# A graph network layer on one core: the order of the prologue, and the reload of x, the output bias and the pair sums of the epilogue

## What was changed

In the prologue the clears are issued only once the last piece of x and the ten weight transfers have landed. `in_bin` moves from the region of the index chunks to that of `parts`; `in_bins` no longer waits for the cast of src, and that of the src columns waits for `in_bins`. VectorE forms the biases after the one-hots; ranks 0 and 1 are taken at quads 8 and 11, rank 2 behind the loop in banks 1 to 3, rank 3 behind the bias products. Products go through four banks in place of two. In the epilogue x is reloaded behind the loads of the first three quads of the accumulators; the output bias is split into three bf16 rows and added by a product with ones, where VectorE had added it to all of x; GpSimd's pair sum of quad q waits for the total of quad q - 1. The diff, cut in its context:

```diff
@@ -112,13 +113,14 @@
-        region3 = sb("region3", [P, max(2 * G * CE, T * BINS * CAP, T * NPE * BINS // 2)])
+        region3 = sb("region3", [P, max(2 * G * CE, T * BINS * CAP)])
         chunk_i = region3[:, 0:2 * G * CE].bitcast(i32).rearrange("p (k g e) -> p k g e", k=2, g=G)
-        in_bin = region3[:, 0:T * NPE * BINS // 2].bitcast(bf16).rearrange("p (t n b) -> p t n b", t=T, b=BINS)
         place = region3[:, 0:T * BINS * CAP].bitcast(bf16).rearrange("p (h t n) -> p h t n", h=2, t=T)
...
-        parts = sb("parts", [P, 4, EB, 3, F], bf16)
+        region8 = sb("region8", [P, max(4 * EB * 3 * F, T * NPE * BINS)], bf16)
+        parts = region8[:, 0:4 * EB * 3 * F].rearrange("p (h b k f) -> p h b k f", h=4, b=EB, k=3)
+        in_bin = region8[:, 0:T * NPE * BINS].rearrange("p (t n b) -> p t n b", t=T, b=BINS)
         region4 = sb("region4", [P, max(NB * F, SLOTS * JT * PC // 2, 6 * T * F + 2 * T * F)])
@@ -430,6 +432,8 @@
+        RANK_BANKS = (4, 4, 1, 4)
         def both(eng, value_of, hybrid, general):
@@ -461,6 +465,8 @@
             load_nodes(3)
+            sp.wait_ge(s_xs[3], 16)
+            sp.wait_ge(s_w, 16 * 10)
             sp.wait_ge(s_zero, 1)
@@ -508,6 +514,17 @@
                 store_parts(q)
+            def load_accs(q):
+                b = quad(q)
+                for a in range(ACCS):
+                    sp.dma_start(acc_sb[:, q % 4, a, 0:len(b) * F].rearrange("p (b f) -> p b f", f=F),
+                                 acc[a][0:N, :].rearrange("(p b) f -> p b f", b=NB)[:, b[0]:b[-1] + 1, :]).then_inc(s_ald[q % 4], 16)
+            def load_first():
+                for q in range(EARLY):
+                    load_accs(q)
+                reload_nodes()
@@ -533,8 +550,8 @@
                 sp.wait_ge(s_dense, sums_until(NPE + SLOTS - 2, 1))
-                reload_nodes()
                 after_scatters(sp, pool_until(NCH))
+                load_first()
@@ -552,21 +569,18 @@
                 sp.wait_ge(s_xg, NCH)
-                reload_nodes()
                 for a in range(ACCS):
                     sp.wait_ge(s_scat[a], 16 * NCH * len(range(a, T, ACCS)))
+                load_first()
...
-            for q in range(NQ):
-                b = quad(q)
+            for q in range(EARLY, NQ):
                 if q >= 4:
                     sp.wait_ge(s_add, q - 3)
-                for a in range(ACCS):
-                    sp.dma_start(acc_sb[:, q % 4, a, 0:len(b) * F].rearrange("p (b f) -> p b f", f=F),
-                                 acc[a][0:N, :].rearrange("(p b) f -> p b f", b=NB)[:, b[0]:b[-1] + 1, :]).then_inc(s_ald[q % 4], 16)
+                load_accs(q)
@@ -583,6 +597,7 @@
             pool.wait_ge(s_cols, 16)
+            pool.wait_ge(s_inbin, T)
             nc.gpsimd.tensor_copy(src_col[:, :, :], src_int).then_inc(s_col, 1)
@@ -645,6 +660,8 @@
                     pool.wait_ge(s_ald[h], 16 * ACCS * (q // 4 + 1))
+                    if q >= 1:
+                        pool.wait_ge(s_add, q)
                     nc.gpsimd.tensor_tensor(acc_sb[:, h, ACCS - 2, 0:n], acc_sb[:, h, ACCS - 2, 0:n], acc_sb[:, h, ACCS - 1, 0:n], ALU.add).then_inc(s_pair, 1)
@@ -853,20 +870,24 @@
-            def bias_rows():
-                dve.wait_ge(s_bias, 1)
-                V.tensor_tensor(bo2_row[:, :], ps[7][:, 2 * F:3 * F], bo2_row[:, :], ALU.add)
-                link(V.tensor_tensor(bf2_row[:, :], ps[7][:, F:2 * F], bf2_row[:, :], ALU.add))
-                link(V.tensor_copy(bf2_hi[:, :], bf2_row[:, :]))
-                link(V.tensor_tensor(bf2_rest[:, :], bf2_row[:, :], bf2_hi[:, :], ALU.subtract))
+            def split(row):
+                link(V.tensor_copy(bf2_hi[:, :], row[:, :]))
+                link(V.tensor_tensor(bf2_rest[:, :], row[:, :], bf2_hi[:, :], ALU.subtract))
                 link(V.tensor_copy(bf2_mid[:, :], bf2_rest[:, :]))
...
                     last = V.scalar_tensor_tensor(bf2_parts[:, t, :], bf2_rest[:, :], is_row[:, 2:3], bf2_sum[:, :], ALU.mult, ALU.add)
-                last.then_inc(s_biasr, 1)
+                return last
+            def bias_rows():
+                dve.wait_ge(s_bias, 1)
+                V.tensor_tensor(bo2_row[:, :], ps[7][:, 2 * F:3 * F], bo2_row[:, :], ALU.add)
+                link(V.tensor_tensor(bf2_row[:, :], ps[7][:, F:2 * F], bf2_row[:, :], ALU.add))
+                split(bf2_row).then_inc(s_biasr, 1)
@@ -875,7 +896,7 @@
                 dve.wait_ge(s_xw, q + 1)
-                V.tensor_tensor(xw[:, b[0]:b[-1] + 1, :], ps[q % 2][:, 0:len(b) * F].rearrange("p (b f) -> p b f", f=F),
+                V.tensor_tensor(xw[:, b[0]:b[-1] + 1, :], ps[q % 4][:, 0:len(b) * F].rearrange("p (b f) -> p b f", f=F),
                                 rstd[:, b[0]:b[-1] + 1].unsqueeze(2).to_broadcast([P, len(b), F]), ALU.mult).then_inc(s_scaled, 1)
@@ -923,7 +944,6 @@
-                dve.wait_ge(s_src16, 1)
                 for t in range(T):
@@ -931,9 +951,10 @@
                 n = BANK_QCS * BINS
+                counts = ps_all[:, RANK_BANKS[t]:RANK_BANKS[t] + 3, 0:n]
                 dve.wait_ge(s_rkps, t + 1)
-                link(V.tensor_tensor(ps_all[:, 4:7, 0:n], ps_all[:, 4:7, 0:n], in_bin[:, t, :, :].rearrange("p (s n) b -> p s (n b)", s=3), ALU.mult))
-                V.tensor_reduce(rank[:, t, :].rearrange("p (s n) -> p s n", s=3), ps_all[:, 4:7, 0:n].rearrange("p s (n b) -> p s n b", b=BINS),
+                link(V.tensor_tensor(counts, counts, in_bin[:, t, :, :].rearrange("p (s n) b -> p s (n b)", s=3), ALU.mult))
+                V.tensor_reduce(rank[:, t, :].rearrange("p (s n) -> p s n", s=3), counts.rearrange("p s (n b) -> p s n b", b=BINS),
                                 AX.X, ALU.add).then_inc(s_rank, 1)
@@ -952,17 +973,19 @@
             diagonals()
-            biases()
             bins()
...
             in_bins()
-            for t in range(T):
-                ranks(t)
-            most()
+            biases()
+            ranks(0)
+            ranks(1)
             variances()
+            ranks(2)
             bias_rows()
+            ranks(3)
             dve.wait_ge(s_std, 1)
             link(V.reciprocal(rstd[:, :], variance[:, :]))
+            most()
             for q in range(NQ + 1):
@@ -1130,9 +1153,7 @@
-            dve.wait_ge(s_last, 16)
-            V.tensor_tensor(xs[:, :, :], xs[:, :, :], bo2_row[:, :].unsqueeze(1).to_broadcast([P, NB, F]), ALU.add).then_inc(s_res, 1)
-            dve.wait_ge(s_res, 1)
+            split(bo2_row).then_inc(s_bo2, 1)
@@ -1163,6 +1184,8 @@
                 dve.wait_ge(s_o2, q + 1)
+                if q == 0:
+                    dve.wait_ge(s_last, 16)
                 if q >= 2:
@@ -1184,7 +1207,6 @@
-            RANKS_AT = (10, 12, 13)
@@ -1210,10 +1232,10 @@
                 pe.wait_ge(s_hT, q + 1)
-                if q >= 2:
-                    pe.wait_ge(s_scaled, q - 1)
+                if q >= 4:
+                    pe.wait_ge(s_scaled, q - 3)
                 for j, b in enumerate(quad(q)):
-                    ins = MM(ps[q % 2][:, j * F:(j + 1) * F], hT[:, b * P:(b + 1) * P], w_in[:, :], start=True, stop=True)
+                    ins = MM(ps[q % 4][:, j * F:(j + 1) * F], hT[:, b * P:(b + 1) * P], w_in[:, :], start=True, stop=True)
                 ins.then_inc(s_xw, 1)
@@ -1226,6 +1248,7 @@
                 pe.wait_ge(s_shift, 1)
+                pe.wait_ge(s_var, 1)
                 MM(ps[7][:, F:2 * F], bf1_less_ln2[:, :], w_f2[:, :], start=True, stop=True)
@@ -1234,11 +1257,17 @@
                     pe.wait_ge(s_base, 2)
+                elif t == 1:
+                    pe.wait_ge(s_rank, 1)
+                elif t == 2:
+                    pe.wait_ge(s_xT, NQ)
+                    pe.wait_ge(s_hT, NQ)
+                    pe.wait_ge(s_square, NQ)
                 else:
-                    pe.wait_ge(s_rank, t)
+                    pe.wait_ge(s_rank, 2)
                 for s in range(3):
                     for b in range(t + 1):
-                        ins = MM(ps[4 + s][:, 0:BANK_QCS * BINS], ones_bf[:, :] if b < t else later_bf[:, :],
+                        ins = MM(ps[RANK_BANKS[t] + s][:, 0:BANK_QCS * BINS], ones_bf[:, :] if b < t else later_bf[:, :],
                                  in_bin[:, b, s * BANK_QCS:(s + 1) * BANK_QCS, :].rearrange("p n b -> p (n b)"), start=(b == 0), stop=(b == t))
@@ -1253,16 +1282,20 @@
                     bases()
-                if q == 6:
-                    bias_products()
-                if q in RANKS_AT:
-                    ranks(RANKS_AT.index(q))
+                if q == 8:
+                    ranks(0)
+                if q == 11:
+                    ranks(1)
+            ranks(2)
+            bias_products()
             product(0)
-            product(1)
-            ranks(T - 1)
+            ranks(3)
+            pe.wait_ge(s_rank, 3)
+            for q in range(1, 4):
+                product(q)
             pe.wait_ge(s_rmax, 1)
```

(14 more changed lines are left out.)

## The program it belongs to

```python
h = relu(layernorm(x))                        # x: 6250 nodes x 128
y = h @ W_in
W_ij = (softplus(edge_attr @ W_f1 + b_f1) - log 2) @ W_f2 + b_f2   # 200000 edges x 20 -> 128
msg = y[dst] * (W_ij * edge_weight)           # dst is sorted
out = segment_sum(msg, src, 6250)             # src is random
x = x + (softplus(out @ W_o1 + b_o1) - log 2) @ W_o2 + b_o2
```

## Where the time went without the edit

| | |
|---|---|
| median of three runs | 2346.69 us |
| the profiled execution, its own time | 2347.22 us |
| its span | 2345.4 us |
| TensorE / VectorE / ScalarE / GpSimd busy | 93% / 79% / 76% / 79% |
| mean granted TensorE clock | 0.976 |
| first window load issued (prologue ends) | 93.3 us |
| last scatter issued | 2253.67 us |
| last quad's output store issued | 2338.07 us |

### One profiled run, no edit

One profiled execution on the slowest core, in us unless ns is written; L12 is line 12 of the kernel. 1 busy time (PEld: TensorE's weight loads), 2 busy tenths in 40 slices (PEclk: granted clock), 3 DMA queues, 4 the chain that ended last, 5 costly groups with the idle time before them and its releaser, 6 DMA issues.

```text
span 2345.4 us, 56553 instructions
## 1 busy us (share of the span) xinstructions
PE 2170.7 (93%) x16953; PEld 1364.1 (58%) x16953; DVE 1848.2 (79%) x3897; ACT 1788.5 (76%) x4171; POOL 1850.0 (79%) x1182
## 2 busy tenths in 40 slices
PE   7599999999999999999999999999999999999945
PEld 4466566666656656666666666656666665666613
DVE  5678788878888888888878887887888878887758
ACT  4588888888888788888878888888888888788803
POOL 1488888888888888888888888888888888888852
PEclk9799999999999999999999999999999999999968
DMA  9465655666565666666556666566565666666564
GB/s 356 125 98 91 92 91 90 91 92 91 89 91 92 89 92 90 92 89 93 89 90 92 90 91 91 91 90 91 91 91 89 91 91 90 92 90 90 78 181 167
DMA packets 350174, 239.83 MB, mean 102 GB/s; under 512 B 89295, under 2 KB 337551, under 8 KB 349539
## 3 DMA queue, kind: packets, MB, share of 16 engines
q0 software_dynamic: 164000, 77.47, 34.6%
q1 hardware_dynamic: 184651, 158.26, 25.2%
q10 hardware_dynamic: 1212, 0.42, 0.1%
HBM read 139.86 MB, written 96.12 MB: 101 GB/s over the span
## 4 chain that ended last, share of the span: by engine, by line
PE 35%; DMA 32%; POOL 13%; issue 13%; DVE 3%; ACT 3%; POOLq 0%; ACTq 0%; SPq 0%; DVEq 0%
DMA acc<-region,target 30%; POOL acc L598 13%; PE ps L1308 10%; PE ps L1327 8%; PE ps L1287 6%; PE ps L1294 4%; PE ps L1274 2%; PE ps L1363 2%; PE ps L1282 2%; ACT region L741 1%; DMA w_f<-in_L_gnn_W_f_dram 1%; PE ps L1241 0%; ACT region L765 0%; DVE region L1153 0%; POOL parts L591 0%
## 5 line engine op out<-in xcount | busy, mean ns | idle before, releaser
L598 POOL DMA_INDIRECT acc<-region,target x1132 | 1802.9, 1593 | 361.5 <-issue 256.4
L1308 PE MATMUL ps<-region 128*128 128x386 bf16 x3024 | 650.5, 336 | 67.1 <-ACT region L741 65.7
L741 ACT ACTIVATE region<-ps 128x386 bf16<-128x386 f32 x756 | 372.6, 493 | 209.8 <-PE ps L1308 202.5
L1327 PE MATMUL ps<-region 64*128 64x448 bf16 x4536 | 497.4, 352 | 9.5 <-DVE region L1036 9.5
L1308 PEld LDWEIGHTS ps<-region 128*128 128x128 bf16 x3024 | 253.5, 97 | 368.0 <-issue 138.2
L997 DVE SCALAR_TENSOR_TENSOR region<-ps,bf_negative,region 128x512 f32<-128x512 f32 x391 | 292.7, 749 | 190.3 <-ACT region L727 185.2
L765 ACT ACTIVATE region<-ps,cut_col 128x128 f32<-128x128 f32 x1564 | 440.3, 363 | 0.7 <-PE ps L1363 0.7
L1287 PE MATMUL ps<-w_f,region 128*128 128x128 f32 x3128 | 438.6, 284 | 0.0
L1287 PEld LDWEIGHTS ps<-w_f,region 128*128 128x128 f32 x3128 | 384.3, 194 | 0.0
L723 ACT ACTIVATE region<-ps,bf 128x512 f32<-128x512 f32 x391 | 268.9, 688 | 74.9 <-PE ps L1274 72.2
L1294 PEld LDWEIGHTS ps<-region 128*128 128x128 f32 x2264 | 294.1, 191 | 27.5 <-DVE region L997 6.2
(11 more groups left out here) (133 smaller groups left out, 1630.8 us busy)
## 6 DMA issues: line engine op xcount, KB each, us to landing
dst_b<-dst_rows SPq DMA_DIRECT2D x391, 128.0 KB
src_b<-src_rows SPq DMA_DIRECT2D x283, 128.0 KB
acc<-region,target POOLq DMA_INDIRECT x1132
attrT<-in_edge_attr_dram SPq DMA_DIRECT2D x782, 20.0 KB
acc<-region SPq DMA_DIRECT2D x20, 640.0 KB, 18.6
xwin<-xw_parts SPq DMA_DIRECT2D x391, 31.5 KB
region<-acc SPq DMA_DIRECT2D x48, 256.0 KB, 4.9
xw_parts<-parts SPq DMA_DIRECT2D x12, 384.0 KB, 2.3
```

What stands on the lines that cost most here:

```text
L598: nc.gpsimd.indirect_dma_start(out=acc[a], out_offset=bass.IndirectOffsetOnAxis(ap=target[:, slot, t:t + 1], axis=0), in_=summed[:, slot, ...
L741: nc.scalar.activation(binned[:, h, j, :], binned_ps[:, 0:PC], ACT.Copy).then_inc(s_binned, 1)
L1308: ins = MM(binned_ps[:, 0:PC], place[:, h % 2, t, j * P:(j + 1) * P], payload_high[:, h % 2, t, :], start=(t == 0), stop=(t == T - 1))
L1327: ins = MM(ps[6 + r][:, 0:NL], binned[rows, slot, j, part * F:(part + 1) * F], in_node[rows, sums_until(kk, i) % 2, slot, :], start=(d == ...
```

## Measured

The edit saved 0.76% of the run time.

| | before | after |
|---|---|---|
| median of four runs, us | 2346.85 (2345.57 to 2349.32) | 2329.11 (2327.22 to 2329.62) |
| ratio, 95% interval | | 0.9924 [0.9912, 0.9935] |
| span of the profiled execution, us | 2345.4 | 2327.0 |
| TensorE / VectorE / ScalarE / GpSimd busy | 93% / 79% / 76% / 79% | 93% / 79% / 77% / 80% |
| first part store issued | 71.89 | 65.91 |

The kernel is 17.7 us faster. (Before, the first window load is issued at 93.96 us, not at 93.3 as the table ahead of the prediction has it.) From the first window load to the last scatter both kernels take 2159.7 us, so the edge loop has no part in it. The spans of the two profiled executions differ by 18.4 us: 4.5 before the loop and 13.9 behind it (91.7 against 77.8 us from the last scatter to the end).

The account below looks back on a forecast made before the run. The edge loop was taken as untouched, SyncE's row-store wait as limiting the prologue and VectorE as pacing the later epilogue. Gains of 9 + 2 + 9 = 20 us from 2346.7 gave 2327 us, in 2320 to 2336.

Parts of the forecast that it names:

- The step: Epilogue: GpSimd's pair sum, released by the total, falls beside operations reading PSUM, which it did not slow; 1.4 us on eight quads.
- The prologue: Before the edge loop: biases behind the bins free VectorE earlier; first part store at 63 instead of 71.89; gain about 9 us.
- The start of the epilogue: Without x's reload the scatters land 6 to 7 us sooner, most is given back; gain 2 us.
- x's lateness: Start of the epilogue: x lies in the queue ahead of quad 3's sums, about 8 us; fourth add near 2284.
- The pace: Epilogue quads, 4.95 us each, VectorE setting the pace: 1.4 us saved on eight quads, less something; gain 9 us.
- TensorE's slow clock: Epilogue: a deduction of unstated size, together with the added bias product, from 1.4 us on eight quads.
- The other direction: Strongest way to slower: late part stores, x's full cost and the old pace, about 2357 us; slower given 0.03.
- part stores past 72 us: Prologue, a term of the slower case: the late clears push the part stores past 72, +4 us.
- x at its full price of 8 us: Start of the epilogue, a term of the slower case: x ahead of quad 3 costs its full 8 us.
- an old pace through TensorE: Epilogue, a term of the slower case: TensorE at half clock keeps the old pace, 4.95 us a quad.

## Looking back

### Why the prediction was right in its time and partly wrong in its terms

The prediction gave 2327 us in a range of 2320 to 2336; 2329.1 was measured. It summed three gains: 9 us in the prologue, 2 at the start of the epilogue, 9 from a quicker pace behind it. They measured 4.5, 5.0 and 8.9 us in the profiled spans. The errors of the first two go opposite ways, and for the most part they cancel, so that the total came within about 2 us is in part luck.

**The main cause.** The largest part of the gain is that GpSimd's sum of accumulators 2 and 3 now waits for VectorE's total of the quad before. Before the change the two ran side by side, both adding from SBUF to SBUF, and the total took 2.16 us instead of 0.69. Now it takes 0.69, and a quad takes 3.55 us instead of 4.95. With this one wait taken out again and all else kept, the total was back at 2.07 us, the quad at 4.93, and the kernel took 2335.4 us, 6.3 above 2329.1. The step was right: VectorE set the pace, and the sum was moved beside an operation that reads one input from PSUM, which kept its 1.05 us. The Trainium skill, SBUF — State Buffer, section "Who interferes with whom", states that a VectorE instruction with two SBUF inputs contends with a GpSimd instruction that reads SBUF, and that one with at most one SBUF input, outside the 2-port modes, does not. The trace agrees, with 2.16 against 0.69 us for the first kind and 1.05 against 1.05 for the second.

**The prologue: mis-sized, 9 us forecast, 4.5 measured.** That moving the biases behind the one-hots frees VectorE from its 9 us wait for the weights was right, and more came of it than forecast: the first scaling stood at 52.8 us instead of 67.5. Beyond the 9 us, VectorE's waits for the rank products fell from 9.9 to 1.6 us, where 3 us less had been forecast, and two instructions beside GpSimd's casts became longer by 2.8 us together (from 0.61 to 2.18 and from 0.28 to 1.50). Which part of the new order shortened the waits for the rank products was not tried. That SyncE would then be the limit, since it must see the row stores land behind the late clears, was right too. The size of this was the miss: the first part store was put at 63 us and came at 65.91, as the weights landed at 23.5 us and the clears could only then go out; and from that store to the first window load it took 23.5 us, not the 22.1 of before, for the first four stores went out together and the first landed after 5.0 us instead of 2.3. Part of this is the execution profiled: three other kernels with the same prologue had the row stores landed at 62.1 to 63.0 us, where the forecast had put 62, the first part store at 64.0 to 64.8 and the first window load at 87.6 to 88.3, which is 5.6 to 6.4 us gained. The late clears give back about half of what the prologue could have gained. With the two waits ahead of the clears taken out, the first window load stood at 84.2 us, 9.7 before the old kernel's, and the kernel took 2323.3 us.

**The start of the epilogue: mis-sized, 2 us forecast, 5.0 measured.** The scatters were expected to land 6 to 7 us sooner without x's reload beside them; the last one took 3.35 us instead of 12.23, which is 8.9. Not foreseen was another 2.4 us: SyncE had spent 2.46 us between the landed scatter and its first load, and with the first loads moved into the branch of the edge loop that stands behind them. With x early and these loads back outside, the piece measured 2.48 us again; with x early and the loads inside it was absent. That most of x's lateness would be given back was right: against the kernel with x early the first load went out 9.3 us sooner after the last scatter, but quad 3's sums then landed behind x, VectorE idled 5.59 us for them, and their add started only 3.1 us sooner, so 6.2 us were given back. With x reloaded early and all else kept the kernel took 2328.3 us, no different from 2329.1. At the end the late x brings 1.3 us by the two profiles, which is no more than the 1.4 us by which two profiles of the same epilogue differ, so whether it brings anything stays open.

**The pace: 9 us forecast, 8.9 measured.** The forecast took 1.4 us on eight quads, 11, less something. In the trace seven totals had been stretched by 1.4 us, an eighth by 0.1 and the add of quad 3 by 0.8, 10.8 in all. Of this 1.9 us were lost again after the wait for quad 3, on two quads of 4.73 and 4.31 us: VectorE idled 1.21 us for quad 3's own pair sum, which the forecast didn't name, and 0.66 us for the output layers of quad 2. This second wait comes from TensorE's slow clock, which the forecast deducted for. TensorE had been idle for 6.91 us up to 2278.99, its granted clock was 0.53 of full speed from 2280 to 2284 us, close to the lower of its two levels, and the pair of products that ScalarE and then VectorE waited for took 2.08 us; from 2284 on, at the full clock, the same pair took 1.02 to 1.13.

**The other direction** was put at 2357 us, by part stores past 72 us (4 us), x at its full price of 8 us and an old pace through TensorE. These terms on 2346.7 make 2358.7, and less if the scatters that land sooner are counted, so the figure isn't their sum. The first two mechanisms exist, but the first part store came at 65.9 us, and the 6.2 us that the late x gave back stay below what it gained; the third didn't occur. The output bias on TensorE was not tried alone; VectorE's add of it was not on the path before, since it ended at 2272.3 and the first sums to be added landed at 2274.1. After the change it could not have stayed ahead of the sums: they were being added at 2258.2 us, and x was issued only at 2259.2. So this part of the change makes room for the late x and the early loads; what it is worth was not measured. The edge loop is untouched: 2159.7 us in both.

### What to carry to other kernels

Where two engines share work on the same tiles, look at one instruction's duration with and without the other engine beside it; an added wait that moves the two apart can be worth more than work taken away, as the one wait was here with 6.3 of 17.7 us. When a long engine chain is shortened, read which queue's list comes next: here twenty bulk clears, held back for a few small weight loads that nobody needed early any more, took half of the prologue's gain. And a transfer moved out of one wait stands in the next: late x freed the scatters by 8.9 us and held quad 3, for a net of about 1 us that no run resolves.

### What was not expected of the hardware

- The total, although it had started 0.32 us ahead of GpSimd's sum (2290.96 and 2291.28 us), was the one that became longer, by about the whole 1.27 us of the other plus 0.2; GpSimd's sum kept its 1.27 us. It isn't always so. In the kernel without the wait one total started 0.33 us ahead and kept its 0.69 us, and the sum took 1.50; and where both had waited for the same load, the one that started first kept its time: an add at 2277.41 took 0.69 us and the sum at 2277.45 took 1.76, a sum at 2274.12 took 1.26 and the add at 2274.14 took 1.79. In a back-to-back row of VectorE instructions the recorded starts, 0.24 to 0.33 us apart, don't tell which of the two will be held up.
- SyncE has 2.46 to 3.45 us without an instruction where it leaves the branch of the edge loop, in the kernel before, the changed one and three of the others. What it does in this time the profile doesn't show.
- The last scatter, of small rows on GpSimd's queue, took 12.2 to 12.7 us to land beside x's reload of 3136 KB on SyncE's queue and 3.35 to 3.37 us without it, in three kernels each.
- The weights landed at about 21.4 to 23.5 us in four executions with the same prologue, and with the clears waiting for them the first window load moved with it, from 87.57 to 89.41 us.
